# Rounding the second product's activations with two ScalarE activations in place of one VectorE step

**Profile.** The page is one execution under the profiler, slowest core; times in us unless marked ns, Lnnn a source line. Parts: engine busy times, 40 slices in busy tenths (PEclk is TensorE's granted clock), DMA queues, the critical chain, the costliest instruction groups (busy, mean ns, idle before and its releaser), DMA issues.

```text
span 2854.6 us, 54769 instructions; the slowest of 8 cores (2836.7 to 2854.6 us)
## 1 busy us (share of the span) xinstructions
PE 2267.9 (79%) x17540; PEld 1285.9 (45%) x17540; DVE 1798.9 (63%) x3510; ACT 1585.5 (56%) x2185; POOL 764.8 (27%) x616
## 2 busy tenths in 40 slices
PE   4888776686478888898499999999983678788897
PEld 2434332242345555564244555555541445455553
DVE  3377788832578888887233444544433678888885
ACT  2577544460455555553138999999930655555551
POOL 2222556600012332235223222221100023322432
PEclk9999877788679999999699999999997889999999
DMA  6467455417301001101422000100028001110000
GB/s 202 155 222 237 126 164 163 150 47 246 127 30 36 29 34 45 38 31 45 148 88 75 16 17 16 46 2 2 2 97 276 34 16 45 45 45 38 31 31 30
DMA packets 103866, 230.26 MB, mean 81 GB/s; under 512 B 8226, under 2 KB 57508, under 8 KB 102564
## 3 DMA queue, kind: packets, MB, share of 16 engines
q1 hardware_dynamic: 103588, 226.75, 24.3%
HBM read 184.78 MB, written 41.94 MB: 79 GB/s over the span
## 4 chain that ended last, share of the span: by engine, by line
PE 38%; DVEq 19%; DVE 18%; issue 9%; ACT 6%; DMA 6%; POOL 2%; SPq 1%; ACTq 0%; POOLq 0%
PE f_y L1049 6%; PE s L470 6%; DVEq L1271 5%; DVEq L1281 4%; DVE T L1269 4%; PE o0b L492 4%; PE m0b L430 4%; ACT PR L609 4%; PE f_h L1033 4%; PE s L418 3%; PE o1b L492 3%; DVE HQ L1315 2%; PE m0a L430 2%; ACT T L1132 2%; DVE U L1272 2%
## 5 line engine op out<-in xcount | busy, mean ns | idle before, releaser
L609 ACT ACTIVATE PR<-s,LC 128x1024 bf16<-128x1024 f32 (+1 forms) x832 | 839.8, 1067 | 267.1 <-PE s L470 217.6
L1049 PE MATMUL f_y<-W2T,HQ 128*128 128x512 fp8e4 x2048 | 544.1, 395 | 138.3 <-DVE HQ L1315 120.3
L1033 PE MATMUL f_h<-XQT,W1T 128*128 128x258 bf16 x4096 | 582.5, 290 | 87.4 <-DVE U L1272 81.2
L1033 PEld LDWEIGHTS f_h<-XQT,W1T 128*128 128x128 fp8e4 x4096 | 415.9, 103 | 270.1 <-issue 130.8
L1198 POOL TENSOR_TENSOR HS<-HS,SB 128x1024 f32<-128x1024 f32 x128 | 332.5, 2626 | 339.5 <-ACT SB L1161 339.2
L1141 ACT ACTIVATE HS<-U 128x256 f32<-128x256 f32 x512 | 211.1, 412 | 335.2 <-DVE U L1272 330.2
L1132 ACT ACTIVATE T<-f_h,CONVB,CONVP 128x256 f32<-128x256 f32 x512 | 283.9, 554 | 164.0 <-PE f_h L1033 160.4
L470 PE MATMUL s<-QT,KT 64*128 64x512 bf16 (+3 forms) x1664 | 329.6, 392 | 40.6 <-ACT PR L609 37.4
L1269 DVE SCALAR_TENSOR_TENSOR T<-f_h,CONVP,T 128x256 f32<-128x256 f32 x512 | 245.6, 480 | 171.1 <-ACT T L1132 134.0
L1049 PEld LDWEIGHTS f_y<-W2T,HQ 128*128 128x128 bf16 x2048 | 200.0, 100 | 336.3 <-issue 192.6
L1272 DVE SCALAR_TENSOR_TENSOR U<-f_h,CONVP,T 128x256 f32<-128x256 f32 x512 | 247.5, 483 | 40.5 <-issue 2.6
(11 more groups left out here) (146 smaller groups left out, 2866.6 us busy)
## 6 DMA issues: line engine op xcount, KB each, us to landing
WU<-w SPq DMA_DIRECT2D x64, 512.0 KB, 5.4
AXIN<-w SPq DMA_DIRECT2D x64, 512.0 KB, 4.2
AXIN<-x SPq DMA_DIRECT2D x32, 512.0 KB, 5.4
AXIN<-xb SPq DMA_DIRECT2D x32, 512.0 KB, 5.6
WST<-wqkv SPq DMA_DIRECT2D x24, 512.0 KB, 7.0
xa<-AXIN SPq DMA_DIRECT2D x16, 512.0 KB, 3.5
XIN<-xa SPq DMA_DIRECT2D x16, 512.0 KB, 5.5
W1T<-w1q SPq DMA_DIRECT2D x8, 1024.0 KB, 16.3
```

Of the source, the lines that this page charges most:

```text
L609: s.activation(free_ap(PR, (n % PRING) * 1024 + r * 128, w), free_ap(SC[n % 2], r * 128, w), AF.Exp, scale=0.125, bias=LC[:, 28 + c % 2:29 ...
L1033: mm = t.matmul(g["f_h%d" % (n % 3)][:, 0:XW], W1T[:, d * DH + ch * 128:d * DH + (ch + 1) * 128], XQT[:, x0 + d * XW:x0 + (d + 1) * XW], s ...
L1049: mm = t.matmul(g["f_y%d" % (2 * k + half)][:], HQ[:, (m % QRING) * TCH + k * 128:(m % QRING) * TCH + (k + 1) * 128], W2T[:, ch * D + half ...
```

**Starting point.**

| what | value |
|---|---|
| time, median of 3 runs | 2852.41 us (2851.83 to 2855.8) |
| the profiled execution, its own time | 2856.08 us |
| its span, slowest core | 2854.6 us (cores 2836.7 to 2854.6) |
| busy over the span: TensorE, VectorE, ScalarE, GpSimd | 79%, 63%, 56%, 27% |
| busy from 2500 to 2600 us: TensorE, VectorE, ScalarE, GpSimd | 81.57, 82.58, 55.32, 24.93 us |
| TensorE's granted clock from 2500 to 2600 us | 0.95 |

**Reference program.**

```python
def act_quant(x):                      # one scale per token
    scale = 127.0 / clip(max(abs(x), axis=-1), 1e-5)
    return clip(round(x * scale), -128, 127) / scale

h = bit_linear(layernorm(x), w1)       # [2048, 1024] x [1024, 4096]
h = depthwise_conv1d(h, conv_w, conv_b)  # 3 taps along the tokens
h = silu(h)
y = bit_linear(h, w2)                  # act_quant(h) x [4096, 1024]
x = x + y
```

**Change tried.** The step that rounds a group of four chunks leaves VectorE's list. ScalarE takes it at the same position as two activations: the first adds 12582912 to the chunks in place, in f32, and the second adds -12582912 and writes bf16. Both take their constant as a bias from a column of `MAG`. The second waits for the first by a new semaphore, `hround`. ScalarE's loop runs to the last position so that the last groups are covered.

```diff
--- before.py
+++ after.py
@@ -1126,7 +1126,7 @@
         xln(j)
     for j in range(3):
         xev(j)
-    for p in range(NS + HC):
+    for p in range(POS + 1):
         if p < NS:
             s.wait_ge(S["h"], p + 1)
             s.activation(g["T0"][:, (p % 3) * TCH:(p % 3 + 1) * TCH],
@@ -1148,13 +1148,29 @@
                     s.wait_ge(S["hamx"], G)
                 s.activation(g["AB"][:], HS[:, ((n - 3) % RING) * TCH:((n - 3) % RING + 4) * TCH],
                              AF.Abs).then_inc(S["habs"], 1)
+        G = (p - HC - LAG + 2) // 4
+        if p >= HC + LAG - 2 and (p - HC - LAG + 2) % 4 == 0 and G < NS // 4:
+
+            s.wait_ge(S["hm"], G + 1)
+            h0, q0 = (4 * G % RING) * TCH, (4 * G % QRING) * TCH
+            s.activation(HS[:, h0:h0 + 1024], HS[:, h0:h0 + 1024], AF.Identity,
+                         bias=g["MAG"][:, 0:1]).then_inc(S["hround"], 1)
+            if G >= 4:
+
+                done = G - 3
+                s.wait_ge(S["hqfree"], done - done // 8)
+                if done // 8:
+                    s.wait_ge(S["y"], done // 8)
+            s.wait_ge(S["hround"], G + 1)
+            s.activation(g["HQ"][:, q0:q0 + 1024], HS[:, h0:h0 + 1024], AF.Identity,
+                         bias=g["MAG"][:, 1:2]).then_inc(S["hq"], 1)
         j = prelude_at(p)
         if j is not None and p % 16 == 4:
             xln(j)
         if j is not None and p % HC in (15, 29):
             xev(j)
         i = p // HC - 1
-        if i >= 0 and p % HC == 10:
+        if 0 <= i < NTC and p % HC == 10:
             s.wait_ge(S["hbc"], i + 1)
             if i >= 2:
                 s.wait_ge(S["hm"], 8 * (i - 1))
@@ -1302,18 +1318,6 @@
                 v.tensor_scalar(g["DG"][:, k * 128:(k + 1) * 128], g["CIDF"][:],
                                 F[:, 28 + k:29 + k], None, OP.mult)
             v.drain().then_inc(S["hdiag"], 1)
-        G = (p - HC - LAG + 2) // 4
-        if p >= HC + LAG - 2 and (p - HC - LAG + 2) % 4 == 0 and G < NS // 4:
-            v.wait_ge(S["hm"], G + 1)
-            if G >= 4:
-
-                done = G - 3
-                v.wait_ge(S["hqfree"], done - done // 8)
-                if done // 8:
-                    v.wait_ge(S["y"], done // 8)
-            h0, q0 = (4 * G % RING) * TCH, (4 * G % QRING) * TCH
-            v.tensor_scalar(HQ[:, q0:q0 + 1024], HS[:, h0:h0 + 1024], MAGIC, MAGIC,
-                            OP.add, OP.subtract).then_inc(S["hq"], 1)
         j = prelude_at(p)
         if j is not None and p % 16 == 2:
             xstat(j)
@@ -1332,7 +1336,7 @@
 FFN_SEMS = ["ldx0", "ldx1", "ldw1_0", "ldw1_1", "ldw1_2", "ldw1_3", "ldw2_0", "ldw2_1",
             "ldw2_2", "ldw2_3", "ldr0", "ldr1", "stx0", "stx1", "xvar", "xpow",
             "xrs", "xn", "xq", "xtr", "xcol", "xpad", "h", "tap0", "conv", "silu", "habs",
-            "hamx", "hmax", "hmaxt", "hdiag", "hbc", "hrow", "hm", "hq", "hqfree", "y",
+            "hamx", "hmax", "hmaxt", "hdiag", "hbc", "hrow", "hm", "hround", "hq", "hqfree", "y",
             "yev"]
 
 
@@ -1385,7 +1389,7 @@
         sb(stack, "TRI", 256, BF16); sb(stack, "LNC", 2); sb(stack, "LAMN", 1)
         sb(stack, "LQK", 256, F32, 1); sb(stack, "FSC", 48); sb(stack, "RS", 10)
         sb(stack, "SR2", 256, F32, 32); sb(stack, "PERS", 8)
-        sb(stack, "MAG", 1); sb(stack, "ACC", NUNIT + 2); sb(stack, "CONVP", 96); sb(stack, "CONVB", 32)
+        sb(stack, "MAG", 2); sb(stack, "ACC", NUNIT + 2); sb(stack, "CONVP", 96); sb(stack, "CONVB", 32)
 
         def ps(st, name, cols, dt=F32):
             g[name] = st.enter_context(nc.psum_tensor(name, [128, cols], dt))
@@ -1475,7 +1479,8 @@
                 v.memset(g["ONES"][:], 1.0)
                 v.memset(g["RS"][:, 8:9], -0.5)
                 v.memset(g["RS"][:, 9:10], 0.5)
-                v.memset(g["MAG"][:], MAGIC)
+                v.memset(g["MAG"][:, 0:1], MAGIC)
+                v.memset(g["MAG"][:, 1:2], -MAGIC)
                 barrier(v, "vector", SB_, 1)
                 attn_dve(v, g, SA, "a")
                 barrier(v, "vector", SB_, 2)
```

**After the run.** Change in run time: +3.1%.

The kernel takes 2943.05 us after the change (median of 4 runs) against 2854.03 us before: a ratio of 1.0309, with a 95% interval from 1.0289 to 1.0329, that is about 88 us more.

What follows compares the result with a forecast made beforehand. The prediction took the VectorE–ScalarE hand-over as the bound: a 9.35 us loop plus 0.8 us makes 10.15 us, 0.45 us more per group; 112 x 0.45 = 50 us gives about 2900 us, between 2815 and 2960 us.

Steps and rivals of the forecast that it cites:

- the pair lies in a loop between the two engines: ScalarE's list: it works in order, no first tap or SiLU can pass the two activations, about 2.4 us with waits.
- the loop: One group of four positions through ScalarE and VectorE, from rounding to SiLU: eight steps, together 9.35 us.
- what comes on top: Per group: ScalarE's input work and copies into XQT, GpSimd's multiply, the residual add; estimated 0.8 us, making 10.15 us.
- the group before: Group of four positions before the change: 300 / 31 = 9.7 us, so the change adds 0.45 us.
- the hand-over between VectorE and ScalarE: Claimed limit of the stage with both products running: in 300 us ScalarE waited 88.6 us for VectorE before SiLU.
- VectorE's work on the input hides under the rounding: VectorE's preparation of input was taken to run during ScalarE's rounding, so the 9.35 us loop leaves it out.
- VectorE as the true limit: Rival: TensorE's three buffers let ScalarE absorb the pair, most of 157 us returns, near 2750 us; chance of faster 0.25.

**Why the prediction was right in direction and gave little more than half of the loss.**

The forecast was slower: 2900 us, between 2815 and 2960 us. The kernel took 2943 us against 2854, inside that range, but the loss was 88 us where 50 us were forecast.

**Right: the pair lies in a loop between the two engines.** The forecast said that ScalarE is far from full but works in order, so that the two activations stand in a loop with VectorE in which each waits for the other. This is the main cause, and it is shown: the same two activations, moved ahead of the SiLU that waits for VectorE, brought the kernel back to 1.001 (0.9971 to 1.0049) of its time before, from 1.0309, which is some 85 us at the same load. In the changed kernel ScalarE waits for VectorE's taps (1.54 us in one group), then holds VectorE's next taps back by 2.28 us of rounding (VectorE waits 2.46 us there). Over 300 us VectorE's idle time ahead of its taps rose from 36.2 to 86.6 us. The order is not the whole cost of the pair: with the pair moved, the kernel was still about 70 us slower than with the rounding left out on both engines (0.9765).

**Right in its path, lucky in its length: the loop.** The forecast walked one group in eight steps (the pair, first tap and SiLU, absolute value, next first tap, VectorE's two taps, running maximum, two taps, SiLU) and added them up as 9.35 us. A traced group takes just these steps, in 8.82 us: 2.28, 1.00, 0.97, 0.71, 0.96, 1.44 and, for the last two, 1.46 us. For what comes on top (ScalarE's work on the input, GpSimd's multiply, the residual add) the forecast set 0.8 us, of which only one piece of 1.23 us per four groups came from a row. In the five blocks with all that work the average group took 81.2 / 8 = 10.15 us, 1.33 us above the traced loop. So the forecast's 10.15 us came out exactly there because a loop too long by 0.53 us met a surcharge too short by as much. Over all blocks from the second on the group took 10.0 us: 1115.4 us in both stages by the starts of the first taps, over 2 x 55.75 groups.

**Wrong in size: the group before.** The forecast set 10.15 us against 9.7 us, which it read from one stretch of 300 us as 300 / 31. That stretch lies where input is prepared too; the five blocks with that work took 76.0 / 8 = 9.5 us a group. Over all blocks with rounding the group before took 1024.9 / 111.5 = 9.19 us, since the last two blocks, with less or none of that work, ran in 8.8 and 8.0 us a group. With 10.0 - 9.19 = 0.81 us the sum is 112 x 0.81 = 91 us, close to the 88 us measured, as it must be, since it is the two stages' measured lengths again. What the forecast missed in part of the last blocks is the limit itself. It had the hand-over between VectorE and ScalarE as the limit everywhere, but in three groups of a stage without work on the input TensorE was busy 20.38 of 20.87 us, at 7.00 us a group. The pair lifted the loop of VectorE and ScalarE above that, to 8.82 us, so that these groups lost 1.82 us each and not 0.45.

**Right, but only where it applies: VectorE's work on the input hides under the rounding.** The trace shows it: VectorE's reduction of the input (from 2551.75 us) and taps (from 2553.63 us) run beside a pair that starts at 2552.25 us, with no wait for ScalarE. Blocks with that work lost 0.65 us per group, the last block, which has none, 1.3 us. The forecast applied the relief to all 56 groups of a stage. That all of this difference comes from the hiding is not shown, since part of the last blocks also had TensorE as its limit before.

**Not what happened: VectorE as the true limit.** The strongest way to a faster kernel was that the whole 1.40 us per group, 157 us, comes back. With the rounding left out on both engines the kernel was only about 67 us faster than before (41 to 93 by the interval). The 1.40 us was a mean of two sizes: of the 128 steps in the trace before, 83 took less than 0.8 us and 44 took between 2.4 and 2.84 us. And the step was not worth its busy time: with it gone, ScalarE and VectorE waited longer for each other (106.0 against 87.8 us and 48.2 against 25.4 us in 300 us), and in the last block TensorE was busy 56.1 of 58.1 us.

Taken together: leaving out the step gives about 67 us, and the changed kernel lies 88 us above the one before, so the pair costs 155 us once the step is gone. That is a difference of the two and no check on them; added to the kernel before, with VectorE's step kept, the pair cost 124 us (103 to 145). One activation in place of the two (0.9951 of the kernel before) cost only 53 us of the 155. A reading of this, not shown by itself, is that the first activation fits partly into waits that ScalarE has anyhow and the second hardly does. What stays open is how far the pair could be hidden: with the pair ahead of SiLU, 1.37 us of it were still in the loop in a traced group, and other places were not tried.

**What to carry to other kernels.**

Where two in-order engines pass each position back and forth, price a moved instruction by where it stands between two hand-overs, not by the busy shares: put it where its engine would wait, ahead of the wait and not behind it. Here that placement alone was worth 85 us, as much as the whole change cost. And take the cost per group before a change from the whole stage, block by block: a stretch in the middle, at 9.7 us a group, hid that the last blocks ran in 8.8 and 8.0 us, with other work, and three of their groups at TensorE's pace.

**What the runs showed of the hardware.**

The running maximum on VectorE got slower in some places when the rounding left that engine. Its row in the kernel before and after (least, median, most in ns):

```profile
L1280 DVE TENSOR_TENSOR AM<-AM,AB x112: 1211/1215/2908, 765.7 to 2798.1; 128x1024 f32<-128x1024 f32 x112
...
L1296 DVE TENSOR_TENSOR AM<-AM,AB x112: 1212/1216/3418, 769.4 to 2892.9; 128x1024 f32<-128x1024 f32 x112
```

Before, all 112 together took 143.8 us; after, they take 161.6 us, and 162.7 us with the rounding left out on both engines, but only 145.9 us where VectorE kept its rounding beside the added pair. In the timeline one of 3.40 us starts at 2628.34 us, while GpSimd is at its multiplies from 2623.69 to 2633.96 us. In the kernel before, the rounding was itself stretched, from a median of 693 to 2832 ns. GpSimd's multiply in turn went from a mean of 2.63 to 2.46 us. So it looks as if part of the delay that the rounding had taken beside GpSimd moved to the running maximum, some 18 us of VectorE's time; which instruction held which back was not tested. The Trainium skill, "GPSIMD Engine Reference", section "Specifications", says that GpSimd shares its SBUF interfaces with VectorE and contends with VectorE instructions that have two SBUF inputs or run in a 2-port mode; the running maximum reads two tensors from SBUF, and its 1216 against 3418 ns agrees with that.
